# Writing the expert token list by scattered DMAs instead of one-hot matmuls

## Chip, cores and metric

One core of a Trainium2 chip. The metric is the device time of one execution in microseconds, the median over runs.

## The reference, cut to what matters

Four layers run one after the other on x of shape (2, 2048, 512), each added to x: a gated wavelet layer, a recurrence with tanh, a mixture of experts, and a leaky recurrence. The mixture of experts (4096 tokens, 8 experts, 2 chosen for each token, 2 shared experts) is where the change lies:

```python
s = jax.nn.sigmoid((router_in @ W_router.T).astype(jnp.float32))
_, topk_idx = jax.lax.top_k(s + router_bias, TOP_K)
...
for e in range(N_EXPERTS):
    h = jax.nn.gelu(x_flat @ r_w1[e].T, approximate=False)
    routed_out = routed_out + h @ r_w2[e].T * gates_full[:, e:e + 1]
out = (shared_out + routed_out) / (N_SHARED + TOP_K)
```

## The kernel before, in words

The program has five stages: the first recurrence (with the wavelet layer folded in), the first shared stage (`shared_part`, part 0), the routed stage (`routed_part`), the second shared stage (part 1), and the leaky recurrence. Each stage is a block: all engines meet at its end.

A shared stage works through 64 items, 4 groups of 512 tokens by 16 blocks of the hidden layer. In item n TensorE does the two first products (`first`, line 1019, 24 matmuls of 128x512) and then the second product of the item before (`second`, line 1034, 12 matmuls). Between them ScalarE and VectorE make the hidden activations: lines 1198 and 1204 on ScalarE, 1533, 1536 and 1540 on VectorE. Every other piece of work is put into an item by a number written out by hand; each engine runs its own list in order and waits on semaphores.

The first shared stage carries the routing beside the products. Items 2 to 25 look at all tokens, store them row by row in DRAM (`x2_rows`) and form the expert scores. From item 26 (`ROUTE_AT`) VectorE runs `route`, one step an item: choose two experts for each token, count, and place each of the 8192 choices in a slot (`spots_of`, line 1359, gives `slots`). Each expert's slots begin at a multiple of 128, so there are 71 tiles of 128 slots (`SLOT_TILES`). Step 6 (`lanes_of`, line 1363) splits a slot into lane and tile; step 7 (`owners`) finds the expert of each tile.

The next stages need the reverse list, `token_of`: the token of each slot, lane on the partitions, tile along the row. Steps 8 to 15 (`list_part`, lines 1374 and 1375) form, for each of the 64 columns of 128 choices, a one-hot matrix of lanes times the token number and a one-hot matrix of tiles, both float16; TensorE multiplies them (line 1126, eight matmuls of 71 columns between the first and the second product of items 35 to 42) and adds all in one PSUM tile. Step 16 (line 1446) copies that to `token_of` and adds 2048, because the numbers are held less 2048. So an empty slot reads token 2048.

In the same items, VectorE sums the absolute values of the routed weights: a load of 1 MB into one of two staging buffers (SyncE, line 872) and a reduction (line 1273), 16 of each from item 27. After item 45 the same buffers carry the routed weights, split into two float16 parts by ScalarE (line 1158) and VectorE (line 1267); the last of these fall behind the last item.

GpSimd does little in this stage: one fill at its start (line 1596), for which TensorE waits, then it waits for `listed`, for the stored rows, and for the product of item 47, and issues four gathers (line 1601), whose row numbers come from `token_of`. The gathered rows are turned by SyncE (line 993) after the group stores. GpSimd gathers the other 67 tiles in the routed stage (line 1667), each with a wait, and rows of the result in the second shared stage (line 1613).

SyncE's queue at the start of the stage: the first look's load (line 891), the routing constants (945), the bias (946), then the weights (872), which wait for the staging buffer.

Of the kernel before, what the change touches and what calls it, by code (L numbers as in the profile page):

```python
# [656 lines left out]
LISTED = 8  # L657
LISTS = 2 * TILES // LISTED
# [56 lines left out]
def shared_part(nc, src, part, keep, x_in, x_out, dram):  # L715
# [8 lines left out]
    gsel, slots = keep["gsel"], keep["slots"]  # L724
# [7 lines left out]
    with ExitStack() as ctx:  # L732
# [33 lines left out]
        if first_part:  # L766
# [7 lines left out]
            lanes, token = scratch(P), scratch(TILES)  # L774
# [18 lines left out]
            at[0] = EBASE + 4 * KD * CW + 2 * KD * GW  # L793
            at_lane = [scratch(LISTED * P // 2, "p (i n) -> p i n", F16, i=LISTED) for _ in range(2)]
            in_tile = [scratch(LISTED * (SLOT_TILES + 1) // 2, "p (i n) -> p i n", F16, i=LISTED) for _ in range(2)]
            assert at[0] <= EBASE + 4 * KD * CW + 2 * KD * GW + 2 * GROUP_TILES * D
# [4 lines left out]
            const_in, zeroed, list_ready, list_used, listed = sem("const_in"), sem("zeroed"), sem("list_ready"), sem("list_used"), sem("listed")  # L801
# [16 lines left out]
        PLACED = COUNTED + 23  # L818
        ROUTED = PLACED + 3
        ROUTE_STEPS = 8 + LISTS + 1  # L820
# [42 lines left out]
        with nc.Block() as block:  # L863
            @block.sync
            def _(sp):
# [77 lines left out]
                if first_part:  # L943
                    load_look(0)
                    sp.dma_start(consts, src["route_const"]).then_inc(const_in, 16)
                    sp.dma_start(bias, src["router_bias"].partition_broadcast(P)).then_inc(const_in, 16)
# [52 lines left out]
            def _(pe):  # L999
# [94 lines left out]
                if first_part:  # L1094
                    pe.wait_ge(zeroed, 1)
                for n in range(ITEMS):
# [25 lines left out]
                    u = n - (ROUTE_AT + 8) - 1  # L1122
                    if first_part and 0 <= u < LISTS:
                        pe.wait_ge(list_ready, u + 1)
                        for i in range(LISTED):
                            mm = nc.tensor.matmul(px[:, 0:SLOT_TILES], at_lane[u % 2][:, i, :], in_tile[u % 2][:, i, 0:SLOT_TILES],
                                                  start=(u == 0 and i == 0), stop=(u == LISTS - 1 and i == LISTED - 1))
                        mm.then_inc(list_used, 1)
# [115 lines left out]
            def _(dve):  # L1244
# [116 lines left out]
                def lanes_of():  # L1361
# [4 lines left out]

                def list_part(u):


                    if u >= 2:  # L1370
                        dve.wait_ge(list_used, u - 1)
                    for i in range(LISTED):
                        c, t = divmod(u * LISTED + i, TILES)
                        nc.vector.tensor_scalar(at_lane[u % 2][:, i, :], lanes, part_f[:, c, t:t + 1], token[:, t:t + 1], ALU.is_equal, ALU.mult)
                        one = nc.vector.tensor_scalar(in_tile[u % 2][:, i, 0:SLOT_TILES], starts, whole_f[:, c, t:t + 1], None, ALU.is_equal)
                    one.then_inc(list_ready, 1)
# [36 lines left out]
                def route(step):  # L1413
                    if step == 0:
                        dve.wait_ge(px_free, LOOKS)
                        dve.wait_ge(xt_stored, 16 * LOOKS)
                        dve.wait_ge(const_in, 32)
# [19 lines left out]
                    elif step == 6:  # L1437
                        lanes_of()
# [90 lines left out]
                for n in range(ITEMS):  # L1529
# [21 lines left out]
                    if first_part:  # L1551
# [6 lines left out]
                        if ROUTE_AT <= n < ROUTE_AT + ROUTE_STEPS:  # L1558
                            route(n - ROUTE_AT)
# [327 lines left out]
```

## Time and profile before

| | before |
|---|---|
| median of 3 runs | 2042.21 us (2041.28 to 2044.04) |
| the profiled execution's own time | 2044.04 us |
| its span, first to last instruction | 2042.2 us |
| mean granted TensorE clock | 0.987 |
| TensorE busy | 1981.3 us (97%) |
| VectorE busy | 1076.5 us (53%) |
| ScalarE busy | 771.9 us (38%) |
| GpSimd busy | 136.2 us (7%) |

How to read it: PE is TensorE's matmuls, PEld its weight loads, DVE VectorE, ACT ScalarE, POOL GpSimd, SP SyncE. Busy leaves out register and semaphore instructions and the issue of DMAs by SyncE. The profile also gives timelines, waits and busy times by stage. The first shared stage lies at 284 to 801 us of the span.

### The profile page before, as it was taken

To read this page: it belongs to the slowest core of one execution; us is meant where nothing else is said; L and a number is where in the kernel's file an instruction comes from. 1 tells how busy PE (TensorE), PEld (TensorE's weight loads), DVE (VectorE), ACT (ScalarE), POOL (GpSimd) and SP (SyncE) were. 2 spreads that over 40 slices of the span, in tenths; PEclk is the share of its full clock that TensorE was granted. 3 is DMA by queue.
4 is the path that set the end of the run, shared out by engine and by line. 5 is a ranking of instruction groups with operands and counts; after the bars stand their busy time and mean duration, and the time that the engine had idled before them with its cause. 6 is when DMAs were issued, how large, how long until landed. Compare 5 with 4: busy or idle time off the path is not lost. (4 is left out here: it accounts for less than half of the span.)

```text
span 2042.2 us, 45727 instructions
## 1 busy us (share of the span) xinstructions
PE 1981.3 (97%) x18308; PEld 1200.7 (59%) x18308; DVE 1076.5 (53%) x2310; ACT 771.9 (38%) x1621; POOL 136.2 (7%) x144
## 2 busy tenths in 40 slices
PE   7999979999999999999999989999999999999997
PEld 4999944444444444444444434444455555999997
DVE  4566646644796644111111157453654554778887
ACT  3444445422121433344433434221222222566564
POOL 0000000000000100111111021020120100000000
PEclk8999989999999999999999999999999999999999
DMA  7033337764252424999999856140230241101111
GB/s 291 13 124 123 125 130 200 218 168 142 105 182 85 165 94 143 222 203 205 202 206 202 178 198 191 67 145 21 75 117 17 63 150 68 44 3 43 41 41 44
DMA packets 248109, 257.98 MB, mean 126 GB/s; under 512 B 192199, under 2 KB 199501, under 8 KB 241294
## 3 DMA queue, kind: packets, MB, share of 16 engines
q1 hardware_dynamic: 237150, 220.33, 37.3%
q0 software_dynamic: 10800, 35.40, 6.2%
q8 instruction: 115, 1.88, 0.4%
q14 instruction: 44, 0.36, 0.1%
HBM read 153.70 MB, written 56.36 MB: 103 GB/s over the span
## 5 line engine op out<-in xcount | busy, mean ns | idle before, releaser
L1019 PE MATMUL sh_p<-xh,arena 128*128 128x512 f16 x2048 | 613.0, 381 | 14.0 <-DVE xl L1278 7.1
L1019 PE MATMUL sh_p<-xl,arena 128*128 128x512 f16 x1024 | 389.9, 381 | 0.0
L1019 PEld LDWEIGHTS sh_p<-xh,arena 128*128 128x128 f16 x2048 | 200.9, 98 | 258.8 <-issue 13.5
L1034 PE MATMUL p<-sh_h_hi,arena 128*128 128x512 f16 x1024 | 304.5, 379 | 0.0
L1198 ACT ACTIVATE sh_sig<-sh_p,fac 128x512 f32<-128x512 f32 x128 | 87.9, 687 | 351.5 <-PE sh_p L1019 351.5
L1770 DVE SCALAR_TENSOR_TENSOR ro_hs<-ro_h,fac,ro_hs 128x512 f16<-128x512 f32 x71 | 53.3, 751 | 307.0 <-ACT ro_hs L1756 280.4
L1204 ACT CAST sh_h_hi<-sh_full_h 128x512 f16<-128x512 f32 x128 | 79.1, 618 | 344.9 <-DVE sh_full_h L1536 344.9
L1713 PE MATMUL ro_pf<-arena,xres 128*128 x852 | 200.8, 387 | 7.3 <-PEq L863 3.9
L1713 PE MATMUL ro_py<-arena,ro_ht 128*128 x852 | 195.8, 380 | 0.7 <-DMA ro_ht<-ro_hs 0.7
L1034 PE MATMUL p<-sh_h_lo,arena 128*128 128x512 f16 x512 | 194.0, 379 | 0.0
L1533 DVE SCALAR_TENSOR_TENSOR sh_half_h<-sh_sig,sh_p 128x512 f32<-128x512 f32 x128 | 87.7, 685 | 199.5 <-ACT sh_sig L1198 199.5
L1019 PEld LDWEIGHTS sh_p<-xl,arena 128*128 128x128 f16 x1024 | 100.6, 98 | 122.3 <-issue 2.5
L1034 PEld LDWEIGHTS p<-sh_h_hi,arena 128*128 128x128 f16 x1024 | 97.7, 98 | 105.8 <-issue 0.4
L1536 DVE TENSOR_TENSOR sh_full_h<-sh_half_h,sh_p 128x512 f32<-128x512 f32 x128 | 88.1, 688 | 125.5 <-PE sh_p L1019 123.7
L1713 PEld LDWEIGHTS ro_pf<-arena,xres 128*128 128x128 f16 x852 | 84.6, 99 | 112.1 <-issue 15.1
L1713 PEld LDWEIGHTS ro_py<-arena,ro_ht 128*128 128x128 f16 x852 | 83.6, 98 | 102.0 <-issue 2.3
L1540 DVE TENSOR_TENSOR sh_h_lo<-sh_full_h,sh_h_hi 128x512 f16<-128x512 f32 x128 | 88.7, 693 | 71.5 <-ACT sh_h_hi L1204 71.1
L271 PE MATMUL leaky_acc<-leaky_x_hi,leaky_wx_hi 128*128 128x256 f32 x368 | 112.0, 304 | 5.9 <-DVE leaky_x_lo L461 5.6
L271 PE MATMUL rnn_acc<-rnn_x_hi,rnn_wx_hi 128*128 128x256 f32 x336 | 100.2, 313 | 6.5 <-issue 3.4
L271 PE MATMUL leaky_acc<-leaky_x_hi,leaky_wx_lo 128*128 128x256 f32 x368 | 103.7, 282 | 0.0
L271 PE MATMUL leaky_acc<-leaky_x_lo,leaky_wx_hi 128*128 128x256 f32 x368 | 103.4, 281 | 0.0
L1752 ACT ACTIVATE ro_h<-ro_pf,fac 128x512 f32<-128x512 f32 x71 | 48.8, 687 | 140.7 <-PE ro_pf L1713 133.1
(273 smaller groups left out, 3086.5 us busy)
## 6 DMA issues: line engine op xcount, KB each, us to landing
stage<-in_shared_w SPq DMA_DIRECT2D x29, 768.0 KB, 4.6
routed_rows<-xres SPq DMA_DIRECT2D x71, 256.0 KB
stage<-in_norms_r SPq DMA_DIRECT2D x16, 1024.0 KB, 4.9
stage<-in_routed_w SPq DMA_DIRECT2D x16, 1024.0 KB, 4.9
stage<-in_norms SPq DMA_DIRECT2D x14, 1024.0 KB, 5.1
arena<-x SPq DMA_DIRECT2D x12, 1024.0 KB, 6.0
rnn_xs<-in_x SPq DMA_DIRECT2D x8, 1024.0 KB, 18.2
x<-xres SPq DMA_DIRECT2D x16, 512.0 KB, 2.6
```

What stands on the lines that cost most here:

```text
L271: mm = nc.tensor.matmul(acc[p][:, m, :], w[:, k, cols], x[p][:, k, :], start=(not gate and m % 2 == 0 and k == 0 and x is x_hi and w is wx ...
L1019: mm = nc.tensor.matmul(p1[u % P1][:], arena[:, w:w + P], x[slot(gl)][:, :, k, :], start=(j == 0), stop=(j == 3 * KD - 1))
L1034: mm = nc.tensor.matmul(p2[m][:], arena[:, w:w + P], h[n % 2][:], start=(i == 0 and j == 0), stop=(i == HID - 1 and j == 2))
L1198: nc.scalar.activation(sig[n % 2][:], p1[2 * n % P1][:], ACT.Sigmoid, scale=fac[:, 0:1]).then_inc(sig_ready, 1)
L1204: nc.scalar.copy(h_hi[n % 2][:], full_h[n % 2][:]).then_inc(hh_ready, 1)
L1533: nc.vector.scalar_tensor_tensor(half_h[n % 2][:], sig[n % 2][:], 2.0 ** -41, p1[2 * n % P1][:], ALU.mult, ALU.mult).then_inc(p1_free, 1)
L1536: nc.vector.tensor_tensor(full_h[n % 2][:], half_h[n % 2][:], p1[(2 * n + 1) % P1][:], ALU.mult).then_inc(p1_free, 1)
L1540: nc.vector.tensor_tensor(h_lo[n % 2][:], full_h[n % 2][:], h_hi[n % 2][:], ALU.subtract).then_inc(h_ready, 1)
L1713: mm = nc.tensor.matmul(out, a[:, lhs + k * P:lhs + (k + 1) * P], experts[:, bass.ds(e, 1), w0 + w + k * D:w0 + w + (k + 1) * D].rearrange ...
L1752: nc.scalar.activation(h[t % 2], pf[t % 2][:], ACT.Gelu, scale=fac[:, 2:3]).then_inc(g_done, 1)
L1770: nc.vector.scalar_tensor_tensor(hs[t % 2][:, D:2 * D], h[t % 2], fac[:, 3:4], hs[t % 2][:, 0:D], ALU.mult, ALU.subtract).then_inc(hs_read ...
```

## The change

The list is no longer multiplied out on TensorE. GpSimd first stores a zeroed `token_of` to a new DRAM tensor `token_list` of 9088 rows of 4 bytes. VectorE's step 6 (`spots_by_row`) makes, with three more small operations, the row in DRAM of each choice (lane times 71 plus tile) in `spots`. When these are there (`chain` at `PLACED`) GpSimd issues 64 scatters: each takes 128 token numbers, one a partition, from `ids`, a new tensor loaded at the stage's start, and writes them to the 128 rows that a column of `spots` names. When all 64 have landed it loads the list back into `token_of` in one DMA and waits for it. Steps 8 to 16 of `route`, the one-hot matrices and the matmuls are gone. An empty slot now reads token 0. TensorE waits at the stage's start for two fills of GpSimd instead of one.

```diff
-        PLACED = COUNTED + 23
+        PLACED = COUNTED + 26
...
                     sp.dma_start(consts, src["route_const"]).then_inc(const_in, 16)
+                    sp.dma_start(keep["ids"][:], src["ids"]).then_inc(const_in, 16)
...
-                    pe.wait_ge(zeroed, 1)
+                    pe.wait_ge(zeroed, 2)
...
-                    u = n - (ROUTE_AT + 8) - 1
-                    if first_part and 0 <= u < LISTS:
-                        pe.wait_ge(list_ready, u + 1)
-                        for i in range(LISTED):
-                            mm = nc.tensor.matmul(px[:, 0:SLOT_TILES], at_lane[u % 2][:, i, :], in_tile[u % 2][:, i, 0:SLOT_TILES],
-                                                  start=(u == 0 and i == 0), stop=(u == LISTS - 1 and i == LISTED - 1))
-                        mm.then_inc(list_used, 1)
...
-                def lanes_of():
+                def spots_by_row():
                     link(nc.vector.tensor_single_scalar(part_i, slots[:], 127, ALU.bitwise_and))
                     link(nc.vector.tensor_copy(part_f, part_i))
                     link(nc.vector.tensor_tensor(whole_f, spot_f, part_f, ALU.subtract))
-
-                def list_part(u):
-                    if u >= 2:
-                        dve.wait_ge(list_used, u - 1)
-                    for i in range(LISTED):
-                        c, t = divmod(u * LISTED + i, TILES)
-                        nc.vector.tensor_scalar(at_lane[u % 2][:, i, :], lanes, part_f[:, c, t:t + 1], token[:, t:t + 1], ALU.is_equal, ALU.mult)
-                        one = nc.vector.tensor_scalar(in_tile[u % 2][:, i, 0:SLOT_TILES], starts, whole_f[:, c, t:t + 1], None, ALU.is_equal)
-                    one.then_inc(list_ready, 1)
+                    link(nc.vector.tensor_scalar(whole_f, whole_f, 1.0 / P, None, ALU.mult))
+                    link(nc.vector.scalar_tensor_tensor(whole_f, part_f, float(SLOT_TILES), whole_f, ALU.mult, ALU.add))
+                    link(nc.vector.tensor_copy(spots[:], whole_f))
...
-                    elif step < ROUTE_STEPS - 1:
-                        list_part(step - 8)
-                    else:
-                        dve.wait_ge(list_used, LISTS)
-                        nc.vector.tensor_scalar(keep["token_of"][:], px[:, 0:SLOT_TILES], 2048.0, None, ALU.add).then_inc(listed, 1)
...
                     nc.gpsimd.memset(full, 1.0).then_inc(zeroed, 1)
-                    pool.wait_ge(listed, 1)
+                    nc.gpsimd.memset(token_of[:], 0).then_inc(zeroed, 1)
+                    pool.wait_ge(zeroed, 2)
+                    pool.dma_start(dram["tokens"].rearrange("(p t) o -> p (t o)", p=P), token_of[:]).then_inc(listed, 16)
+                    pool.wait_ge(listed, 16)
+                    pool.wait_ge(const_in, 48)
+                    pool.wait_ge(chain, PLACED)
+                    for t in range(TILES):
+                        for c in range(2):
+                            nc.gpsimd.indirect_dma_start(dram["tokens"], bass.IndirectOffsetOnAxis(ap=spots[:, c, t:t + 1], axis=0),
+                                                         keep["ids"][:, t:t + 1], None).then_inc(spread, 16)
+                    pool.wait_ge(spread, 16 * 2 * TILES)
+                    pool.dma_start(token_of[:], dram["tokens"].rearrange("(p t) o -> p (t o)", p=P)).then_inc(list_in, 16)
+                    pool.wait_ge(list_in, 16)
                     pool.wait_ge(xt_stored, 16 * LOOKS)
                     pool.wait_ge(p1_filled, 2 * (PART_GROUPS - 1) * HID)
```

The waits of `route` for the constants go from 32 to 48 with the added load, and the lane and token tables leave the constants.

## Rows read from the trace of the kernel before

In a timeline a row has the start in us from the span's start, the duration in us, the engine, the line, the operation, what it writes and reads, and how many neighbours are merged in the row (x8); in brackets the idle time before it and what ended that. In the table of stages a row has the stretch and its length, then for TensorE, its weight loads, VectorE, ScalarE and GpSimd the busy us and the instructions, then the granted clock, the share of the DMA engines and GB/s. In the table of groups the last columns are busy us, mean ns of one, and idle us before. "SPq" is SyncE's queue of DMA issues.

**Rows 1.** The page, busy times and TensorE's line of the forty slices.

```profile
PE 1981.3 (97%) x18308; PEld 1200.7 (59%) x18308; DVE 1076.5 (53%) x2310; ACT 771.9 (38%) x1621; POOL 136.2 (7%) x144
...
PE   7999979999999999999999989999999999999997
```

**Rows 2.** Busy times by stretch: the first shared stage, and the list's part of it.

```profile
284.00:801.00 517.00, 514.47 (x2766) 239.52 (x2766) 318.30 (x513) 171.70 (x234) 6.15 (x5) 0.99 0.49 152
...
575.00:633.00 58.00, 57.96 (x324) 27.22 (x323) 55.13 (x145) 11.58 (x18) 0.00 (x0) 1.00 0.39 138
```

**Rows 3.** Timeline of TensorE, 570 to 645 us.

```profile
575.34 0.42 PE L1126 MATMUL sh_px<-arena 128*128 128x71 f16 x8
575.60 0.60 PE L1034 MATMUL p<-sh_h_hi,arena 128*128 128x512 f16 x2
...
583.37 0.42 PE L1126 MATMUL sh_px<-arena 128*128 128x71 f16 x8
...
631.75 0.43 PE L1126 MATMUL sh_px<-arena 128*128 128x71 f16 x8
```

**Rows 4.** Timeline of the weight loads: the last burst, and two items without one.

```profile
631.74 0.31 PEld L1126 LDWEIGHTS sh_px<-arena 128*128 128x128 f16 x8 [0.53 <-DVE arena L1375]
...
780.27 0.31 PEld L1034 LDWEIGHTS p<-sh_h_hi,arena 128*128 128x128 f16 x2
...
788.04 0.31 PEld L1034 LDWEIGHTS p<-sh_h_hi,arena 128*128 128x128 f16 x2
```

**Rows 5.** Timeline of VectorE, 557 to 576 us.

```profile
557.91 0.22 DVE L1365 TENSOR_TENSOR arena<-arena 128x64 f32<-128x64 f32 x1
...
560.37 0.68 DVE L1533 SCALAR_TENSOR_TENSOR sh_half_h<-sh_sig,sh_p 128x512 f32<-128x512 f32 x1
...
573.25 2.29 DVE L1273 TENSOR_REDUCE sums<-stage 128x4 f32<-128x2048 f32 x1
575.45 0.68 DVE L1533 SCALAR_TENSOR_TENSOR sh_half_h<-sh_sig,sh_p 128x512 f32<-128x512 f32 x1
```

**Rows 6.** Groups of VectorE's instructions, 540 to 700 us.

```profile
L1540 DVE TENSOR_TENSOR sh_h_lo<-sh_full_h,sh_h_hi 128x512 f16<-128x512 f32 x20 | 13.8, 692 | 11.0 <-ACT sh_h_hi L1204 10.9
```

**Rows 7.** Gathers on GpSimd's timeline; time to landing of those of line 1613.

```profile
674.14 0.94 POOL L1601 DMA_INDIRECT xh<-x_rows,token_of  x1 [0.30 <-issue]
675.38 2.97 POOL L1601 DMA_INDIRECT xl<-x_rows,token_of  x1 [0.30 <-issue]
...
DMA to landing us min/median/max: 3.2/4.0/7.4
```

**Rows 8.** Timeline of VectorE beside the longest gather.

```profile
675.18 2.35 DVE L1267 SCALAR_TENSOR_TENSOR arena<-stage,scl,arena 128x2048 f16<-128x2048 f32 x1 [1.21 <-ACT arena L1158]
```

**Rows 9.** Timeline of the stage's start.

```profile
284.86 0.20 POOL L1596 MEMSET arena<- 128x128 f32 x1 [283.54 <-POOLq L155]
...
285.13 1.16 SPq L946 DMA_DIRECT2D arena<-in_router_bias  x1
...
286.49 1.01 PE L1019 MATMUL sh_p<-xh,arena 128*128 128x512 f16 x2 [7.15 <-DVE xl L1278]
...
289.68 10.41 SPq L872 DMA_DIRECT2D stage<-in_shared_w  x3
```

**Rows 10.** Timeline of the stage's end: SyncE, VectorE and ScalarE.

```profile
794.54 5.08 SPq L993 DMA_TRANSPOSE xres<-xh  x2
...
799.50 4.65 DVE L1267 SCALAR_TENSOR_TENSOR arena<-stage,scl,arena 128x2048 f16<-128x2048 f32 x2 [1.22 <-ACT arena L1158]
...
799.76 2.00 ACT L1158 ACTIVATE arena<-stage,scl 128x2048 f16<-128x2048 f32 x1 [0.29 <-DMA stage<-in_routed_w]
```

**Rows 11.** The page's DMA queues: packets, MB, share of 16 engines.

```profile
q1 hardware_dynamic: 237150, 220.33, 37.3%
q0 software_dynamic: 10800, 35.40, 6.2%
```

**Rows 12.** Loads into the staging buffers, 500 to 700 us, issue to landing.

```profile
DMA to landing us min/median/max: 4.7/4.9/6.7
```

More of the change, by code:

```diff
@@ L656 @@
 ROUGH_CHUNK, ROUGH_STEPS, ROUGH_AT = 2, 28, 35
-LISTED = 8
-LISTS = 2 * TILES // LISTED
 TOP16 = 60000.0
@@ L723, in shared_part @@
     inv, scl, fac = keep["inv"], keep["scl"], keep["fac"]
-    gsel, slots = keep["gsel"], keep["slots"]
+    gsel, slots, spots = keep["gsel"], keep["slots"], keep["spots"]
     group = ORDER[part]
@@ L773, in shared_part @@
             consts = at[0]
-            lanes, token = scratch(P), scratch(TILES)
             upper, offset = scratch(P), scratch(2 * 264, "p (h n) -> p h n", h=2)
@@ L792, in shared_part @@
             assert at[0] <= EBASE + 4 * KD * CW + 2 * KD * GW
[L793 to L796, printed above, removed]
             lead_hi, lead_done = sem("lead_hi"), sem("lead_done")
@@ L800, in shared_part @@
             wrx, wr_hi, wr_lo = keep["wrx"], keep["wr_hi"], keep["wr_lo"]
-            const_in, zeroed, list_ready, list_used, listed = sem("const_in"), sem("zeroed"), sem("list_ready"), sem("list_used"), sem("listed")
+            const_in, zeroed, listed, spread, list_in = sem("const_in"), sem("zeroed"), sem("listed"), sem("spread"), sem("list_in")
         else:
@@ L817, in shared_part @@
         COUNTED = CHOSEN + 9
-        PLACED = COUNTED + 23
+        PLACED = COUNTED + 26
         ROUTED = PLACED + 3
-        ROUTE_STEPS = 8 + LISTS + 1
         AHEAD = 2
@@ L1416, in route @@
                         dve.wait_ge(xt_stored, 16 * LOOKS)
-                        dve.wait_ge(const_in, 32)
+                        dve.wait_ge(const_in, 48)
                         link(nc.vector.tensor_tensor(sel, s, every(bias), ALU.add))
@@ L1437, in route @@
                     elif step == 6:
-                        lanes_of()
+                        spots_by_row()
                         assert done[0] == PLACED
@@ L1557, in _ @@
                             scores(a)
-                        if ROUTE_AT <= n < ROUTE_AT + ROUTE_STEPS:
+                        if ROUTE_AT <= n < ROUTE_AT + 8:
                             route(n - ROUTE_AT)
@@ L1795, in build @@
                 "xres": [xres0, sm("xres1", [P, 2, KD, CW])], "xh": pair("xh", F16), "xl": pair("xl", F16),
-                "wr_hi": sm("router_hi", [P, KD, EXPERTS], F16), "wr_lo": sm("router_lo", [P, KD, EXPERTS], F16), "gsel": sm("gsel", [P, 2, TILES]), "slots": sm("slots", [P, 2, TILES], I32),
-                "token_of": sm("token_of", [P, SLOT_TILES], I32), "owner": sm("owner", [1, SLOT_TILES], I32),
+                "wr_hi": sm("router_hi", [P, KD, EXPERTS], F16), "wr_lo": sm("router_lo", [P, KD, EXPERTS], F16), "gsel": sm("gsel", [P, 2, TILES]), "slots": sm("slots", [P, 2, TILES], I32), "spots": sm("spots", [P, 2, TILES], I32),
+                "ids": sm("ids", [P, TILES], I32), "token_of": sm("token_of", [P, SLOT_TILES], I32), "owner": sm("owner", [1, SLOT_TILES], I32),
                 "brow": sm("brow", [1, D]), "b_lo": sm("b_lo", [1, D], F16), "b2": sm("b2", [P, D], F16), "decay": sm("decay", [P, KD]),
@@ L1842, in layout @@
     before = each(np.less.outer(e, e).T)
-    route_const = np.concatenate([each(np.arange(P)), np.arange(TOKENS).reshape(TILES, P).T - 2048, upper, offset, before, each(np.arange(EXPERTS, 0, -1)), each(np.arange(SLOT_TILES + 1) * P)],
+    route_const = np.concatenate([upper, offset, before, each(np.arange(EXPERTS, 0, -1)), each(np.arange(SLOT_TILES + 1) * P)],
                                  axis=1).astype(np.float32)
@@ L1855, in layout @@
         "norms": np.ascontiguousarray(norms), "norms_r": np.ascontiguousarray(blocks("r_w1", "r_w2")), "route_const": route_const,
+        "ids": np.ascontiguousarray(np.arange(TOKENS, dtype=np.int32).reshape(TILES, P).T),
         "ident": np.eye(P, dtype=np.float32), "ones": np.ones((4, P), np.float32), "sel": np.equal.outer(np.arange(BATCH), np.arange(P) % BATCH).astype(np.float32),
@@ L1873, in declare @@
     dram = {"xt": nc.dram_tensor("x2_rows", (TOKENS, 2 * D), F16, kind="Internal").ap(),
-            "y": nc.dram_tensor("routed_rows", (SLOTS, D), F32, kind="Internal").ap()}
+            "y": nc.dram_tensor("routed_rows", (SLOTS, D), F32, kind="Internal").ap(),
+            "tokens": nc.dram_tensor("token_list", (SLOTS, 1), I32, kind="Internal").ap()}
     return src, out, x2, x3, dram
```

## Prediction, made before the changed kernel was run

> **What bounds the kernel now.** I began with the page's busy times and its forty slices [rows 1]: TensorE is busy 97% of the span, and all but a few slices of its line read 9. So a change counts by what it does to TensorE's queue, or by a new wait that TensorE would meet. Next came the busy times by stage [rows 2]. The change lies in the first shared stage, 284 to 801 us: there TensorE is busy 514.47 of 517 us at a granted clock of 0.99 to 1.00, VectorE 318 us, ScalarE 172 us, GpSimd 6 us. In the 58 us in which the list is built TensorE is busy 57.96 us, VectorE 55.13 us, GpSimd nothing, and the DMA engines 39%. Then the timelines of TensorE and of its weight loads [rows 3, 4], to see what the list costs the engine that sets the pace; the timeline of VectorE [rows 5, 6]; GpSimd's indirect DMAs [rows 7, 8], the nearest relatives of the new scatters; and last the stage's two ends [rows 9, 10], where a late list or a longer setup would show.
>
> **What is removed from TensorE.** Eight bursts of eight 128x71 matmuls. The eight of a burst start with the line at 575.34 and the next product starts at 575.60: 0.26 us [rows 3]. The pitch of the items says the same: 583.37 less 575.34 is 8.03 us with a burst, 788.04 less 780.27 is 7.77 us without one [rows 3, 4], again 0.26 us. (The duration printed for one matmul, 0.38 or 0.42 us, is a pipelined one; the starts count.) Eight bursts are 2.08 us. The last burst starts at 631.75. Seven pitches of 8.03 us after 575.34 would be 631.55, so 0.20 us more went into a wait, and the weight load at 631.74 names it: it waited for VectorE's one-hot rows of line 1375 [rows 4]. That wait goes too. Sum: 2.08 + 0.20 = 2.28 us off TensorE. Both ends of the unknown are near: 2.1 if the wait is not there in another execution, 2.6 if it is all of the 0.53 us that the weight load shows.
>
> **What is removed from VectorE.** 64 pairs of one-hot operations, sixteen an item, a good part of the 55.13 us [rows 2]. I cost this at nothing beyond the 0.20 us, since VectorE is not what TensorE waits for. The product's first half at 575.45 [rows 5] is done at 576.1; TensorE needs it for the second half of the next item, which begins 2.6 us (12 matmuls of 7.77/36 = 0.216 us) after the second product at 575.60, plus 2.6 us for the next item's first half, so at 580.8: 4.7 us of slack. It is this slack that covers VectorE's edits.
>
> **What is added to VectorE.** Three small operations after the last of the positions at 557.91 [rows 5]: two at about 0.25 us from start to start and one cast of the same size, 0.75 us together (between 0.5 and 1.0). They fall in a heavy item: the next first half, at 560.37 now, comes at 561.1. Its deadline by the reckoning above is near 565.0 (the burst's item begins at 570.17, the one before at 562.4, plus 2.6), and it is done 0.7 us after its start, so 3.9 us of slack become 3.2. Cost: nothing. Without that cover it would be 0.75 us.
>
> **What is added to SyncE and at the start.** One small load of 16 KB of token numbers, issued between two others near 285 us. An issue takes up to 1.16 us (the one at 285.13), and what stands behind it on the queue is the weight load at 289.68, which waits for VectorE until then [rows 9]; hidden. TensorE now waits also for the second fill of GpSimd: 0.20 us for the first, at 284.86, as much again for the second of fewer columns, so 285.3 against the start of TensorE at 286.49, which VectorE's splits set [rows 9]. Cost nothing, with 1.2 us of cover.
>
> **What is added to GpSimd.** A store of the zeroed list, long before it matters; 64 scatters of 128 numbers of 4 bytes; a wait for them; the list's load; a wait. The trace has no scatter. The nearest row is the gather on the same engine: 0.94 us by duration, and 1.24 us from start to start when nothing holds it (674.14 to 675.38) [rows 7]. The scatters can begin when the three additions are done, near 558.9. I take 1.25 us: 64 of them are 80 us, to 639. Landing is 4.0 us for a gather, 7.4 at most [rows 7], and as much again for the load: the list is there at about 647. The gathers that read it stand behind GpSimd's wait for the third group of items anyway, and are issued up to 674.14 [rows 7], from about 670 after the change: some 23 us to spare, and that is not the deadline that counts. Behind GpSimd's gathers stand two transposes which SyncE issues at 794.54 [rows 10], 792.3 after the gain. Counting back landing of the scatters, the list's load, two gathers and their landing (4.0 + 4.0 + 2.5 + 4.0 = 14.5 us), the last scatter may be issued at 777.8: the 64 have 219 us, **3.4 us each**. Below that price nothing reaches TensorE. One gather of the trace took 2.97 us, from 675.38 [rows 7], beside a VectorE split of 2.35 us from 675.18 [rows 8]; all 64 at 2.97 + 0.30 us would be 209 us, still inside.
>
> The Trainium skill, "SBUF — State Buffer", section "Who interferes with whom", has a rule for such a pair: a VectorE instruction with two SBUF inputs, or in a two-port mode, and GpSimd lock each other out for a whole instruction. The 2.97 us beside the 2.35 us split agrees with it in direction. By that page, a GpSimd DMA of 620 ns took about 3100 ns under a VectorE copy; 64 such would be about 198 us, an estimate from that page, and by it the list would come just in time.
>
> In the window of the scatters VectorE has, per item, one subtraction of 0.69 us with two such inputs [rows 6] (in four of the items one more such operation), and the 2.29 us reductions [rows 5] have one. The opposite case, VectorE held behind GpSimd, would be one or two times 0.95 us an item, under the 4.7 us of slack. So I cost the pairing at nothing on TensorE: 0 to 9 us on GpSimd, hidden.
>
> **The DMA engines.** 64 x 128 = 8192 packets. The hardware queue's 237150 packets took 37.3% of 16 engines' 2042.2 us: 51 ns each; the software queue's 10800 took 6.2%: 188 ns each [rows 11]. So the scatters want 26 us of every engine, or 96 us by the upper price. At the lower one the share rises from 39% to about 70%; at the upper one they run at 1.5 us each and end near 655, well before 777.8. The loads they meet are of 1 MB, landing in 4.9 us, 6.7 at most [rows 12], each asked for a whole item and more before its reduction: two pitches of 7.77 us less 2.29 us is 13.3 us. Doubled by sharing they take 9.8 (13.4 by the worst). Cost on TensorE: 0 to 0.1 us.
>
> The Trainium skill, "DMA: Bandwidth & Descriptors", section "Specifications", says that transfers under 512 B are read, changed and written back. No row here shows the price of a 4-byte write. It would speak for the upper price above, which this sum bears.
>
> **Does the gain arrive?** The stage ends with VectorE's two last splits, 799.50 to 804.15, the second of which waits through ScalarE for a load [rows 10]. The load is issued after VectorE's split of the item before, and every step of that chain is counted in TensorE's items. It shifts as a whole. After the stage nothing is changed. So the whole 2.28 us should arrive.
>
> **Sum.** The profiled execution took 2044.04 us, 1.8 us more than its span and 1.8 us above the median of the three runs. 2044.04 - 2.28 = 2041.8 for that one, and by the median 2042.21 - 2.28 = **2039.9 us**, 0.11% faster. That is under the 0.2%, 4.1 us, which a measurement of this kernel can tell from no change.
>
> **Rivals.**
> - *The list comes late (slower).* If a scatter waits until the one before has landed, or GpSimd's queue fills and it does so from then on, a scatter costs 4.0 + 0.3 us (7.7 by the longest landing). 64 x 4.3 = 275 us against 219: TensorE meets the routed stage 56 us late, about 2096 us; by 7.7 us, 274 us late. It decides above 3.4 us a scatter. Against it: gathers start 1.24 us apart while each needs 4.0 us to land, so at least four are in flight together. For it: the trace never has more than four. Chance 0.07. The lock above, stretching each scatter to over 3.4 us, would do it too, from 2042 upwards: 0.02.
> - *The loads starve (slower).* If 4-byte packets hold the 16 engines so that a 1 MB load takes 20 us, VectorE waits 20 - 13.3 = 6.7 us before a reduction, 2.0 more than its slack of 4.7, and TensorE waits those 2 us in each of some 8 items: 16 us, 2056 us. It decides where a load takes more than 18 us, almost four times its 4.9. Chance 0.06; and 0.04 for a small loss of this kind, or of another unseen one, just over the bound.
> - *The gain is lost before the end (no change).* The stage's end hangs on the 1 MB load that shares the DMA engines with the two transposes [rows 10]; if its place moves by 2 us, the 2.28 us are gone: 2042.2 us. Chance 0.12.
> - *More than the sum.* VectorE, 55 of 58 us busy, could hold back more than the profile names, 5 us in all: 2037 us. TensorE's 57.96 of 58 us speak against it. Chance 0.05.
> - *My forecast:* 0.64, of which 0.04 by spread falls beyond 0.2% faster.
>
> Faster by over 0.2%: 0.04 + 0.05 = 0.09. Slower: 0.07 + 0.02 + 0.06 + 0.04 = 0.19. Within: 0.60 + 0.12 = 0.72. The three runs of before spread from 0.9 below to 1.8 above their median. The range takes the forecast and the lost gain with that spread on both sides and the smallest losses: 2037.0 to 2046.0. The two large losses stay outside.
>
> **What would show it.** Right: TensorE's items near 575 to 632 us at a pitch of 7.77 us; 64 scatters from about 559 to 639, 1.25 us apart; line 1267's last split and the transposes 2.3 us earlier; the routed stage as long as before. Wrong: a scatter pitch over 3.4 us and the transposes late; a VectorE reduction that waits for a load of norms; TensorE idle on VectorE between 558 and 640; a span shorter in the items but not at 801.

## Result, and the profile after

| | before | after |
|---|---|---|
| median of 4 runs each | 2041.74 us (2038.61 to 2044.04) | 2099.82 us (2097.85 to 2102.77) |
| span of the profiled execution | 2042.2 us | 2101.2 us |
| mean granted TensorE clock | 0.987 | 0.973 |

The ratio is 1.0287, 95% interval 1.0268 to 1.0305: the changed kernel is 58 us slower, where 2.3 us less had been forecast. The page of the profile after, its busy times, TensorE's line of the forty slices, the granted clock and two DMA queues, which answer to [rows 1] and [rows 11]:

```profile
PE 1989.2 (95%) x18244; PEld 1198.6 (57%) x18244; DVE 1050.9 (50%) x2184; ACT 771.5 (37%) x1621; POOL 198.6 (9%) x211
...
PE   7999979999937999899999989999999999999997
...
PEclk8999989999957999999999999999999999999999
...
q1 hardware_dynamic: 237294, 220.27, 35.7%
q0 software_dynamic: 12912, 35.51, 6.2%
```

One place stands out. The twelfth slice of TensorE's line (each is 52.5 us, so 578 to 630 us) reads 3, the thirteenth 7, and the clock line reads 5 and 7 in the same two. All 9s stood there before. TensorE has 64 matmuls fewer, as the diff says, and is still later. The busy times by stretch of the changed kernel (columns as in [rows 2]):

```profile
560.00:580.00 20.00, 20.00 (x95) 9.05 (x93) 12.40 (x13) 2.61 (x4) 15.19 (x16) 1.00 0.74 257
580.00:600.00 20.00, 8.70 (x25) 2.24 (x23) 3.58 (x3) 0.62 (x1) 15.29 (x16) 0.66 0.20 60
600.00:620.00 20.00, 4.35 (x8) 0.84 (x8) 0.00 (x0) 0.00 (x0) 15.27 (x16) 0.50 0.02 0
620.00:640.00 20.00, 4.10 (x7) 0.73 (x7) 0.69 (x1) 1.29 (x2) 15.13 (x17) 0.50 0.02 0
640.00:648.00 8.00, 1.79 (x4) 0.35 (x4) 0.00 (x0) 0.00 (x0) 1.89 (x3) 0.50 0.03 5
...
866.00:2101.00 1235.00, 1203.90 (x10762) 717.51 (x10762) 587.34 (x1364) 473.32 (x1091) 129.29 (x133) 0.99 0.44 116
```

Read the counts in brackets down the first column. From 600 to 620 us TensorE issues 8 matmuls, where 20 us at its usual 0.216 us hold 93. VectorE and ScalarE issue none at all. Only GpSimd keeps its pace, 16 scatters in each 20 us. The DMA engines are 2% busy there. Summed, 580 to 648 us hold 44 matmuls where 315 fit: 271 missing, 58.5 us at 0.216. The rest is no longer than before (1235 us from 866 us on, 1237 from 805 us on before). So the loss is in these 68 us and the few behind them in which the clock comes back.

What holds TensorE there, first as its waits from 284 to 870 us (line, what it waited for, us in total, times, longest), then its timeline:

```profile
PE sh_p L1012 <- issue: 31.5, 16, 3.6
PE p L1027 <- issue: 17.3, 11, 2.2
PE sh_p L1012 <- DVE xl L1264: 7.5, 1, 7.5
PE ro_pf L1698 <- PEq L855: 4.1, 1, 4.1
```

```profile
582.32 0.38 PE L1012 MATMUL sh_p<-xh,arena 128*128 128x512 f16 x1
584.26 0.38 PE L1012 MATMUL sh_p<-xh,arena 128*128 128x512 f16 x1 [1.56 <-issue]
...
617.86 0.59 PE L1012 MATMUL sh_p<-xh,arena 128*128 128x512 f16 x1 [2.21 <-issue]
620.66 0.59 PE L1012 MATMUL sh_p<-xl,arena 128*128 128x512 f16 x1 [2.21 <-issue]
623.46 0.59 PE L1012 MATMUL sh_p<-xh,arena 128*128 128x512 f16 x1 [2.21 <-issue]
...
647.96 1.29 PE L1012 MATMUL sh_p<-xh,arena 128*128 128x512 f16 x2 [1.51 <-issue]
```

The releaser is "issue": the engine waited for nothing that the profile shows, neither VectorE nor a DMA. The matmuls 617.86, 620.66 and 623.46 belong to one product; the program has no wait between them, and they start 2.80 us apart. So TensorE's instructions do not reach it, or do not get through. The clock then falls to 0.50, 1.2 GHz of the two levels, after the matmuls have thinned out (the duration of one goes from 0.38 to 0.59 us); it is a consequence, and small beside gaps of 2.2 us.

GpSimd in the same stretch, and VectorE (where a row says "remote", the profile names no engine that ended the wait):

```profile
560.24 1.02 POOL L1578 DMA_INDIRECT token_list<-ids,spots  x1 [273.44 <-DVE spots L1354]
561.57 0.97 POOL L1578 DMA_INDIRECT token_list<-ids,spots  x1 [0.30 <-issue]
...
640.65 0.96 POOL L1578 DMA_INDIRECT token_list<-ids,spots  x1 [0.30 <-issue]
643.10 0.58 POOL L1581 DMA_DIRECT2D token_of<-token_list  x1 [1.49 <-DMA token_list<-ids,spots]
733.73 0.98 POOL L1586 DMA_INDIRECT xh<-x_rows,token_of  x1 [90.05 <-PE sh_p L1012]
```

```profile
576.54 0.69 DVE L1506 SCALAR_TENSOR_TENSOR sh_half_h<-sh_sig,sh_p 128x512 f32<-128x512 f32 x1 [3.15 <-remote]
582.88 0.69 DVE L1509 TENSOR_TENSOR sh_full_h<-sh_half_h,sh_p 128x512 f32<-128x512 f32 x1 [5.64 <-remote]
...
634.00 0.69 DVE L1506 SCALAR_TENSOR_TENSOR sh_half_h<-sh_sig,sh_p 128x512 f32<-128x512 f32 x1 [46.86 <-remote]
```

The 64 scatters run from 560.24 to 640.65, 80.41 / 63 = 1.276 us apart; the list's load is issued 2.5 us after the start of the last. The row of the gathers says that they waited 90 us for TensorE's items, not for the list. VectorE is late from about 573 us, 13 us after the first scatter, TensorE from 582 us, 22 us after, and TensorE is back at 648 us, 7 us after the last. So the suspect was the stream of scatters, but by a path that is in none of my steps: not lateness, not bandwidth. The experiments take the stream apart. Each is an edit of the changed kernel.

### The profile page after: what moved, and what is told of

Read it like the earlier page. It is cut to its first block and busy times, and to the rows that moved or that the text cites. A ratio compares the mean times of both kernels' runs of the same rounds, so it can differ in the third digit from the quotient of the medians.

```text
span 2101.2 us, 45542 instructions
## 1 busy us (share of the span) xinstructions
PE 1989.2 (95%) x18244; PEld 1198.6 (57%) x18244; DVE 1050.9 (50%) x2184; ACT 771.5 (37%) x1621; POOL 198.6 (9%) x211
## 3 DMA queue, kind: packets, MB, share of 16 engines
q0 software_dynamic: 12912, 35.51, 6.2%
## 5 line engine op out<-in xcount | busy, mean ns | idle before, releaser
L1012 PE MATMUL sh_p<-xl,arena 128*128 128x512 f16 x1024 | 391.6, 382 | 10.5 <-issue 10.3
L1598 POOL DMA_INDIRECT arena<-routed_rows,slots x64 | 64.2, 1003 | 404.0 <-PE sh_px L1037 392.9
```

The costliest lines, as they stand in the source:

```text
L1012: mm = nc.tensor.matmul(p1[u % P1][:], arena[:, w:w + P], x[slot(gl)][:, :, k, :], start=(j == 0), stop=(j == 3 * KD - 1))
L1598: nc.gpsimd.indirect_dma_start(y[number % 2], None, dram["y"], bass.IndirectOffsetOnAxis(ap=slots[:, c, t:t + 1], axis=0)).then_inc(y_in[n ...
```

## Experiments

**Without the scatters.**

```
-for t in range(TILES):
-    for c in range(2):
-        nc.gpsimd.indirect_dma_start(dram["tokens"], ... spots[:, c, t:t + 1] ...).then_inc(spread, 16)
-pool.wait_ge(spread, 16 * 2 * TILES)
```

> The changed kernel with its 64 scatters left out (the list stays all zero, so the routed rows are those of token 0 and the output is not the reference's); the three added VectorE operations, the store and the load of the list stay. Theory W (the dense stream of 4-byte writes of the scatters holds the other engines back) and theory I (a dense stream of indirect DMAs issued by GpSimd does it, whatever they move) both expect the whole loss gone and the 2.28 us of the prediction there: 2039.5, 0.1% faster than before. A rival theory R, that something else of the change costs it (the second fill, the list's load, the removed list work that changes the pace of VectorE), expects 2060 to 2100 us still.

Measured: 2038.1 us (10 runs) against 2040.63 (19 runs of before on this chip), ratio 0.9987 (0.9977 to 0.9996). TensorE has no wait at all between 560 and 640 us. The loss is the scatters' alone; three new VectorE operations, the 16 KB load and the second fill of GpSimd cost nothing that shows.

**Gathers in their place**, of the same 128 numbers of 4 bytes.

```
-nc.gpsimd.indirect_dma_start(dram["tokens"], IndirectOffsetOnAxis(ap=spots[:, c, t:t + 1], axis=0), keep["ids"][:, t:t + 1], None)
+nc.gpsimd.indirect_dma_start(token_of[:, 2 * t + c:2 * t + c + 1], None, dram["tokens"], IndirectOffsetOnAxis(ap=spots[:, c, t:t + 1], axis=0))
```

> The changed kernel with each of the 64 scatters turned round into a gather of the same 128 numbers of 4 bytes (read from the list's rows in DRAM, written to one column in SBUF; the list stays zero, so the output is not the reference's). Theory W expects no loss: about 2040 us, and no idle TensorE while the 64 are issued. Theory I expects the same loss as the changed kernel: about 2100 us, with TensorE idle for about 60 us between 580 and 650 us.

Measured: 2102.18 us (one run). TensorE's waits between 284 and 801 us:

```profile
PE p L1027 <- issue: 26.6, 12, 2.2
PE sh_p L1012 <- issue: 25.2, 16, 2.2
```

51.8 us in 28 waits, against 48.8 in 27. Small writes to memory, and their possible reading back, are out: a stream of reads does the same.

**The scatters spread over the items**, three to an item.

```
 for c in range(2):
+    if (2 * t + c) % 3 == 0:
+        pool.wait_ge(p1_filled, 2 * (34 + (2 * t + c) // 3))
     nc.gpsimd.indirect_dma_start(...)
```

> The changed kernel with the scatters spread: three for each item of TensorE, from item 34 to 55, one group each 7.8 us instead of one scatter each 1.27 us. If what counts is density (instructions or semaphores of the other engines run dry after some 20 us of a dense stream), the loss is gone: about 2040 us, 0.1% faster than before, list ready near 735 us, ahead of the 792 us at which the transposes need rows. If each scatter takes its toll wherever it stands (62 us over 64, 0.97 us each), the time stays near 2100 us.

Measured: 2035.83 us (10 runs), ratio to before 0.9979 (0.9969 to 0.9989). It is faster than both kernels. The stretch 560 to 640 us of the kernel without scatters, and then of this one:

```profile
560.00:640.00 80.00, 80.00 (x372) 36.27 (x371) 47.51 (x51) 16.17 (x25) 0.00 (x0) 1.00 0.46 167
```

```profile
560.00:640.00 80.00, 80.00 (x372) 36.27 (x371) 50.12 (x53) 16.11 (x25) 34.75 (x32) 1.00 0.51 171
```

372 matmuls in both. The same 64 scatters, three at a time, cost TensorE nothing. What matters is how they are issued.

**Half of the scatters**, at their dense pitch.

```
-for t in range(TILES):
+for t in range(TILES // 2):
...
-pool.wait_ge(spread, 16 * 2 * TILES)
+pool.wait_ge(spread, 16 * TILES)
```

> The changed kernel with the first 32 of its 64 scatters only (half of the list is left zero, so the output is not the reference's), as dense as before: they end near 601 us instead of 642 us. In the changed kernel TensorE runs on for 22 us after the first scatter and then nearly stands until 6 us after the last. If that is a threshold and then a standstill, TensorE stands from 582 to 607 us: a loss of some 22 us, 2062 us. If each scatter takes a fixed toll: 31 us, 2071 us. If the stall needs a longer stream: 2040 us.

Measured: 2058.94 us (one run), some 21 us above the kernel without scatters; with all 64 it was 62 us. The last scatter starts at 597.01, and the last held matmul, from TensorE's timeline, is this:

```profile
602.54 0.59 PE L1027 MATMUL p<-sh_h_lo,arena 128*128 128x512 f16 x1 [0.81 <-issue]
```

Half the stream, a third of the loss: the first 20 us or so are free, and the standstill outlasts the start of the last scatter by 5.5 us. Of the three expectations it is the first, a threshold and then a standstill.

**Each scatter waits for the one before to land.**

```
     nc.gpsimd.indirect_dma_start(...).then_inc(spread, 16)
+    pool.wait_ge(spread, 16 * (2 * t + c + 1))
```

> The changed kernel with a wait on each scatter's landing before the next is issued, so that one is in flight at a time. From the landing seen at the end of the dense stream (the wait for the last scatter ends 1.5 us after it) the pitch should be some 2.7 us, 64 of them 175 us, the list ready near 740 us, ahead of 792. If the number in flight or the density of the stream matters, TensorE does not stand: 2036 to 2040 us, as with three scatters an item. If what counts is that the stream is long and without a pause, however thin, TensorE stands again: over 2100 us.

Measured: 2051.33 us (5 runs), ratio 1.0051 (1.0032 to 1.007). No standstill: between 290 and 800 us TensorE has no wait on issue. But the last scatter starts at 801.86 us; they are 244.4 / 63 = 3.9 us apart, where 2.7 had been expected, and the list is late. GpSimd's timeline and TensorE's first matmul of the routed stage:

```profile
801.86 0.96 POOL L1578 DMA_INDIRECT token_list<-ids,spots  x1 [1.47 <-DMA token_list<-ids,spots]
804.56 0.58 POOL L1582 DMA_DIRECT2D token_of<-token_list  x1 [1.75 <-DMA token_list<-ids,spots]
807.00 0.98 POOL L1587 DMA_INDIRECT xh<-x_rows,token_of  x1 [1.86 <-DMA token_of<-token_list]
```

```profile
819.67 6.75 PE L1699 MATMUL ro_pf<-arena,xres 128*128 x24 [22.86 <-PEq L855]
```

That wait was 4.1 us in the changed kernel: 18.8 us more, of which 15.5 are left in the median against the spread version, measured on another chip; against before, on its own, the loss is 10.5. This is the first rival of the prediction, made real: a scatter that waits for the landing, and a last one 24 us after the forecast's deadline of 777.8. The rival had a loss of 56 us, at 4.3 us a scatter.

**GpSimd busy without DMAs**: 300 fills of the list.

```
-for t in range(TILES): ... indirect_dma_start ... ; pool.wait_ge(spread, 16 * 2 * TILES)
+for t in range(300):
+    nc.gpsimd.memset(token_of[:], 0).then_inc(spread, 1)
+    pool.wait_ge(spread, t + 1)
```

> The 64 scatters are replaced by 300 fills of the small list tile on GpSimd, each waiting for the one before (no DMA; the list stays zero, so the output is not the reference's), some 70 to 120 us of GpSimd work without a pause. Theory I (the issue of DMAs by GpSimd) expects no loss: about 2038 us. A rival, theory P (GpSimd busy without a pause is enough, through a path shared with the other engines), expects TensorE idle for a similar share of that time: over 2080 us.

Measured: 2036.79 us (one run), and TensorE waits for nothing from 500 to 700 us. GpSimd's timeline:

```profile
558.47 64.35 POOL L1577 MEMSET token_of<- 128x71 int32 x300 [272.60 <-DVE spots L1354]
```

300 instructions and as many semaphore signals in 64 us hold up nobody. It takes DMAs.

**Plain stores** of 128 numbers to fixed places instead of scatters.

```
-nc.gpsimd.indirect_dma_start(dram["tokens"], ...).then_inc(spread, 16)
+pool.dma_start(dram["tokens"][(2 * t + c) * P:(2 * t + c + 1) * P, :], keep["ids"][:, t:t + 1]).then_inc(spread, 16)
```

> The 64 scatters are replaced by 64 plain stores of the same 128 numbers of 4 bytes, issued by GpSimd without a pause, each to 128 neighbouring rows (the list is in a wrong order, so the output is not the reference's). If any dense stream of DMAs issued by GpSimd holds the other engines, TensorE stands as long as the stream is (0.6 to 0.7 us of issue each and a gap of 0.3: some 60 us): 2060 to 2100 us. If it takes the indirect form (addresses read from SBUF and written as descriptors one by one), about 2038 us.

Measured: 2077.35 us (one run), 41.5 us slower than the spread version, but along another path. GpSimd issues all 64 in 34 us, 0.53 us apart, the last lands at 624 us, and the rows of GpSimd and VectorE, TensorE's wait and the matmul that ends it are:

```profile
558.40 33.89 POOL L1578 DMA_DIRECT2D token_list<-ids  x64 [272.94 <-DVE spots L1354]
```

```profile
621.75 2.29 DVE L1259 TENSOR_REDUCE sums<-stage 128x4 f32<-128x2048 f32 x1 [39.01 <-DMA stage<-in_norms_r]
```

```profile
PE sh_p L1012 <- DVE sh_half_h L1506: 37.1, 2, 36.1
```

```profile
624.68 1.03 PE L1012 MATMUL sh_p<-xh,arena 128*128 128x512 f16 x2 [36.11 <-DVE sh_half_h L1506]
```

Here TensorE waits for VectorE by name, and VectorE for a 1 MB load, whose issue by SyncE, beside the 64 stores, takes 34.9 us from 589.5 on. That is the prediction's second rival, in this variant and not in the changed kernel. On the standstill the run tells this: TensorE has no wait on issue in it, and from 624.68 us it runs without a gap. The runs below find some 1.4 us for each indirect DMA of a dense stream; at that price 64 stores from 558.40 on would have held TensorE until 648. So a dense stream of plain DMAs, with as many packets on the software queue as the changed kernel (12912), does not do it; the indirect form does.

**Four dense bursts of sixteen**, four items apart.

```
+    if (2 * t + c) % 16 == 0:
+        pool.wait_ge(p1_filled, 2 * (34 + (2 * t + c) // 4))
```

> The changed kernel with the same mean density as three scatters an item, but in four dense bursts of 16 (20 us each), one at items 34, 38, 42 and 46. If mean density over some 30 us counts, no loss: 2036 to 2040 us. If a dense run of 13 to 22 us is enough to bring the engines to a stand (in the changed kernel ScalarE and VectorE run late from 573 us on, 13 us after the first scatter, TensorE from 582), each burst costs a few us, and more if the stand outlasts the burst by 6 us: 2045 to 2075 us.

Measured: 2037.56 us (one run). TensorE's only wait from 540 to 700 us is one of 0.4 us on issue. Sixteen at the full pitch, some 20 us, are harmless if a pause follows, as if something built up and drained.

**Sixteen numbers in each scatter** instead of 128.

```
-... spots[:, c, t:t + 1] ... keep["ids"][:, t:t + 1]
+... spots[0:16, c, t:t + 1] ... keep["ids"][0:16, t:t + 1]
```

> The changed kernel with each of the 64 scatters moving 16 numbers instead of 128 (the rest of the list is left zero, so the output is not the reference's), as many instructions and completions as before, an eighth of the packets. If it is the descriptors and packets that hold the other engines, TensorE does not stand: 2035 to 2040 us. If it is the issue and the completion of a DMA as such, TensorE stands as long as the stream is: about 2095 us at the same pitch of 1.27 us, less if 16 numbers are issued faster.

Measured: 2112.58 us (one run), more than with 128 numbers. GpSimd's timeline, and TensorE's first and last held matmul:

```profile
562.73 0.84 POOL L1578 DMA_INDIRECT token_list<-ids,spots  x1 [0.30 <-issue]
563.88 0.84 POOL L1578 DMA_INDIRECT token_list<-ids,spots  x1 [0.31 <-issue]
...
634.85 0.59 POOL L1581 DMA_DIRECT2D token_of<-token_list  x1 [1.37 <-DMA token_list<-ids,spots]
```

```profile
577.84 0.38 PE L1012 MATMUL sh_p<-xl,arena 128*128 128x512 f16 x1 [2.42 <-issue]
...
649.24 0.58 PE L1012 MATMUL sh_p<-xh,arena 128*128 128x512 f16 x1 [0.79 <-issue]
```

An eighth of the numbers are no cheaper. The pitch fell to 1.15 us, and the standstill outlasts the last scatter (632.64) by 16.6 us instead of 7. The cost does not go by the numbers moved. The expected eighth of the packets did not come, though: this is the software queue's row of the page, and the changed kernel's has as many packets.

```profile
q0 software_dynamic: 12912, 35.48, 6.2%
```

The kernel without scatters has 10864, so a scatter is 32 packets with 128 numbers and with 16. These runs cannot tell a price for each indirect DMA from one for each of its 32 packets.

**Five to an item.**

```
+    if (2 * t + c) % 5 == 0:
+        pool.wait_ge(p1_filled, 2 * (34 + (2 * t + c) // 5))
```

> The changed kernel with five scatters an item, 6.3 us of stream and 1.4 us of pause in each 7.8 us, a mean pitch of 1.55 us where the dense stream has 1.27 and three an item have 2.6. If only a stream without any pause does the harm: 2035 to 2040 us. If the limit is a mean rate that lies between 1.27 and 1.55 us a scatter, the same; if it lies between 1.55 and 2.6, TensorE stands for part of the 100 us: 2045 to 2090 us.

Measured: 2037.78 us (one run); TensorE busy 140.00 of the 140 us from 560 to 700. The mean pitch is 7.77 / 5 = 1.55 us. Of the expected outcomes it is the one without loss: the limit lies below 1.55.

**Three small fills after each scatter**, an even pitch without a pause.

```
     nc.gpsimd.indirect_dma_start(...).then_inc(spread, 16)
+    for _ in range(3):
+        nc.gpsimd.memset(token_of[:], 0).then_inc(thin, 1)
+        thins += 1
+        pool.wait_ge(thin, thins)
```

> The changed kernel with three small fills on GpSimd after each scatter (0.21 us each by the run with fills alone), a steady pitch of 1.9 us for 64 scatters, to about 681 us, the list ready near 690, ahead of 792. If the harm comes from the rate (a backlog that grows for some 20 us and then holds the other engines), there is none at this pitch: 2035 to 2040 us. If it comes from a stream that never pauses, each at its own pace, TensorE stands for up to 100 us: 2060 to 2140 us.

Measured: 2038.16 us (one run), no wait of TensorE. The pitch is 1.84 us where nothing else holds a scatter (602.02 to 603.86) and 1.96 on the mean. It is the rate that counts; no long pause is needed.

**One fill after each scatter**, to find the edge.

```
+    for _ in range(1):
+        nc.gpsimd.memset(token_of[:], 0).then_inc(thin, 1)
...
```

> The changed kernel with one small fill on GpSimd after each scatter, a steady pitch of about 1.48 us. In four runs with a standstill, its end less the first DMA's start, over the number of DMAs, is 1.37 to 1.42 us (changed kernel 87.7/64, gathers 90.2/64, 32 scatters 45.4/32, 16 numbers 88.9/64), at pitches of 1.27, 1.25, 1.27 and 1.15 us. The backlog theory reads this as 1.4 us of a shared service for each DMA that GpSimd issues: a stream slower than that does no harm, so at 1.48 us no standstill, 2036 to 2039 us, 0.1 to 0.2% faster than before, whole list ready near 660 us. If the limit lies between 1.48 and the 1.55 us of five an item, or the pause is what heals, not the rate, TensorE stands for part of the stream: 2045 to 2100 us.

Measured: 2048.69 us (9 runs) against 2040.94 (12), ratio 1.003 (1.0016 to 1.0045). GpSimd's timeline and TensorE's waits:

```profile
615.51 0.96 POOL L1579 DMA_INDIRECT token_list<-ids,spots  x1 [0.28 <-POOL token_of L1582]
...
616.92 0.97 POOL L1579 DMA_INDIRECT token_list<-ids,spots  x1 [0.28 <-issue]
...
618.33 0.96 POOL L1579 DMA_INDIRECT token_list<-ids,spots  x1 [0.28 <-issue]
```

```profile
PE sh_p L1012 <- issue: 4.0, 11, 0.6
PE p L1027 <- issue: 2.4, 5, 0.8
```

From one scatter to the next it is 1.41 us here, 1.44 on the mean of all. The same waits appear, small: 6.4 us in all, about an eighth of the changed kernel's 48.8. Smaller gaps are not in that row: from 560 to 660 us TensorE has 410 matmuls here and 466 in the spread version, 56 or 12.1 us at 0.216 us each, about the whole loss. So the expected 2036 to 2039 us, for a pitch of 1.48, was missed; a pitch of 1.41 to 1.44 is at the edge and not beyond it, and no run lies between it and 1.55.

**Together.** The table orders the indirect streams by pitch. The last column divides the time from the first DMA to the last matmul held on issue by the number of DMAs; it is left out where no matmul is held, and for one fill, where the holding ends with the stream and the division would give only the pitch.

| variant | pitch, us | loss, us | us per DMA |
|---|---|---|---|
| sixteen numbers each | 1.15 | 77 | (649.24 - 560.36) / 64 = 1.39 |
| gathers | 1.27 | 66 | (649.75 - 559.59) / 64 = 1.41 |
| changed kernel | 1.28 | 64 | (647.96 - 560.24) / 64 = 1.37 |
| half of them | 1.29 | 23 | (602.54 - 557.16) / 32 = 1.42 |
| one fill after each | 1.44 | 13 | - |
| five to an item | 1.55 | 2 | - |
| four bursts of sixteen | 1.85 (1.27 within) | 2 | - |
| three fills after each | 1.96 | 2 | - |
| three to an item | 2.6 | 0 | - |

(Pitch is the mean from the first to the last. Loss is against the 2035.83 us of the spread version; several are single runs and the chips differ, so 2 us in it is no loss.) Four streams of different length, rate, size and direction come to the same 1.37 to 1.42 us per DMA, and the loss is nearly gone where the pitch comes up to that, a small one being left at 1.44, and gone at 1.55. It reads like something that takes some 1.4 us for each indirect DMA of GpSimd, 16 numbers or 128. Issue faster than that, and a backlog of 1.4 - 1.28 = 0.12 us grows with each; once it is deep enough, other engines' instructions are held as well, until it has drained. At 1.15 us it grows by 0.25 each, and 64 x 0.25 = 16 us would be left after the last, where 16.6 are seen; but that is the division of the table read backwards, and no further evidence. What is further evidence is the beginning: a backlog that grows faster should hold TensorE sooner. It does, 577.84 - 2.42 - 560.36 = 15 us after the first scatter at 1.15 us, against 584.26 - 1.56 - 560.24 = 22 at 1.28. The runs show a rate; that a backlog lies behind it is argued from them, and what sets it is not shown.

What that something is stays open. It isn't the DMA engines (2% busy), nor GpSimd's instructions or signals as such (300 fills), nor writes, nor DMAs of GpSimd in general (plain stores). The scatters themselves do not queue for it on their way to memory: GpSimd's wait for the last of the dense stream ends 1.49 us after that scatter (the row at 643.10), and where one is in flight at a time it is 1.47 us (the row at 801.86). A starved loading of the program's code is untried; the profile has no packet on the instruction queues from 600 to 640 us, but the 15 matmuls of that stretch come one by one, most of them at an even pitch, which speaks against it. From 609 to 635 us the held matmuls are 2.80 us apart, and a matmul is two instructions of TensorE, its weight load and itself: 1.40 us for each, the same figure; so TensorE's instructions may take turns with the DMAs at it. That is only argued, and before and after that stretch held matmuls are also 1.4, 2.1 and 4.2 us apart. Every run here carries the records of the profiler, so none tells whether the recording takes part; and the same DMAs from another engine's queue weren't tried.

## Why the prediction was wrong, step by step

- **TensorE's saving, 2.28 us: right.** The first shared stage of the spread version runs from TensorE's start at 286.43 to the routed stage at 803.0, 516.6 us against 286.49 to 805.31 = 518.8 before: 2.2 us less. The product's start moves from item to item by 582.83 - 575.06 = 7.77 us, as said, where [rows 3] had 8.03.
- **VectorE's edits, the small load, the second fill at nothing: right.** Without the scatters nothing is lost.
- **Pitch and place of the scatters: right.** 1.276 us for 1.25, from 560.24 to 640.65 for 559 to 639.
- **The lock between VectorE and GpSimd, 0 to 9 us on GpSimd, hidden: right.** In the changed kernel it hardly shows (957 to 1380 ns a scatter, 962 at the median), as VectorE itself stands still for most of the stream. In the spread version, where VectorE runs at its full pace, 19 of the 64 took 1.34 to 1.40 us and the rest about 0.96. Each of the 19 starts within 0.2 us behind the start of the item's subtraction, line 1513, which has two SBUF inputs; together they lose some 8 us. One such pair:

```profile
584.40 0.69 DVE L1513 TENSOR_TENSOR sh_h_lo<-sh_full_h,sh_h_hi 128x512 f16<-128x512 f32 x1
```

```profile
584.53 1.40 POOL L1580 DMA_INDIRECT token_list<-ids,spots  x1 [0.30 <-issue]
```

  Beside the splits of line 1253, which take 2.3 us and have two such inputs, scatters took 2.48 to 2.79 us with three fills after each, and up to 3.03 where each waits for the last to land, like the 2.97 us of [rows 7]. The Trainium skill, "SBUF — State Buffer", section "Who interferes with whom", says that the port pair which the two share is an exclusive lock, and that a VectorE instruction with two SBUF inputs contends for it with a GpSimd instruction that reads SBUF. The trace agrees, with 1.40 against 0.96 us.
- **DMA engines, 26 us of each at least: too high.** The software queue has 2112 packets more than in [rows 11], 32 for each scatter and 64 for the list's store and load, not 8192, and its share of 16 engines' time goes from 6.2% of 2042.2 us to 6.2% of 2101.2: 3.7 us, give or take 2 for the rounding. It had no effect.
- **The deadline of 3.4 us a scatter: right as a bound for the list.** At 3.9 us the routed stage starts late, as the waiting variant shows. In the changed kernel the list was there some 85 us before the gathers could use it.
- **"Below that price nothing reaches TensorE": this step failed.** It costed what is added to GpSimd by three ways only, the list's lateness, the lock and the DMA engines' time, and each of them by how long one scatter takes. The cost lies in the rate of a long dense stream: 64 indirect DMAs 1.28 us apart hold up the issue of TensorE, VectorE and ScalarE for 66 us, 62.9 us of the stage's 579.4 (866.48 - 287.10, against 518.8 - 2.3). None of the rivals was it. The sentence that should have weighed more was in the rival on lateness: the trace never has more than four such DMAs in a row. I used it for the chance of one way of being late, 0.07, and not for the whole step, which went sixteen times beyond what the rows showed.

## What to carry to other kernels

Work moved to an engine that is idle isn't free if it is a long stream of DMAs: compare its length and pitch with the longest that the trace shows running well, and give what lies beyond a real chance of loss. Pace such a stream by the items of the engine that sets the time, here three scatters an item, which kept the change's 2.2 us and made a version faster than both kernels (0.9979, interval 0.9969 to 0.9989). When several engines stand still at once on "issue", with the DMA engines idle, look for what the one engine that keeps its pace is doing.

## What the runs showed of the hardware beyond the forecast

- A dense stream of GpSimd's indirect DMAs stalls the issue of TensorE, VectorE and ScalarE. At a pitch of 1.28 us VectorE is late after 13 us and TensorE after 22, until 7 us after the last; at 1.15 TensorE is held after 15 us, until 16.6 us after the last. At 1.44 the loss is small (13 us); bursts of 16 and means of 1.55 us and more have none that shows.
- A scatter that starts just behind a VectorE instruction with two SBUF inputs takes longer: 1.40 us for 0.96 beside one of 0.69 us, up to 3.03 beside one of 2.3 us.
- The cost of such a DMA on GpSimd itself hardly depends on its size: 0.96 us with 128 numbers, 0.84 with 16, and 32 packets on the software queue either way.
- 64 plain stores of 128 numbers, issued in 34 us, kept a VectorE reduction waiting 39.0 us for a 1 MB load; TensorE had no wait on issue beside them.
- In the standstill TensorE's granted clock went from 1.00 to 0.50, 2.4 to 1.2 GHz, and came back after it (1.00 from 658 to 670 us).
- The spread version's span is 6.8 us under the one of before, of which the change's stage gives 2.2. Most of the rest is at the start of the routed stage, in the granted clock: 25 us from its start, first before, then spread:

```profile
805.30:830.30 25.00, 21.67 (x72) 8.62 (x73) 4.90 (x7) 6.73 (x10) 4.49 (x5) 0.75 1.01 255
```

```profile
803.00:828.00 25.00, 20.95 (x88) 9.12 (x89) 4.86 (x7) 7.96 (x12) 4.82 (x5) 0.93 1.05 281
```

The clock there was 0.87 in the changed kernel as well as without scatters. What sets it wasn't tried, so the part of 0.9979 that goes beyond 2.2 us (0.9989) isn't put down to the change.
